# Normalizer of the linear-attention term taken in two halves, and four PSUM banks for its matmuls instead of two

## The diff under test

The Ln and Exp passes over `s2_zb` are each done in two halves of four heads, the first half right after the second pair of copies, the second after the fourth. The linear matmuls of the 8 heads rotate through banks 4, 5, 0, 1 instead of 4, 5; each waits for the add of four heads before it in place of two, and heads 2 and 3 also for the last copies out of banks 0 and 1. The multiply of a head waits for the half that holds it.

```diff
+            if hp % 2 == 1:
+                half = hp // 2
+                zbf = s2_zb[:, 4 * half:4 * half + 4, :].rearrange("p s t -> p (s t)")
+                W("scalar", (lambda zbf: lambda e: e.activation(zbf, zbf, AF.Ln, bias=s_con[:, 2:3]))(zbf),
+                  waits=[("act", zev[hp])], inc="act")
+                lnv = pl.val["act"]
+                W("scalar", (lambda zbf: lambda e: e.activation(zbf, zbf, AF.Exp, scale=s_con[:, 4:5]))(zbf),
+                  waits=[("act", lnv)], inc="act")
+                zdone[half] = pl.val["act"]
+
+        LBNK = (4, 5, 0, 1)
         for hh in range(H):
-            zb_ = hh % 2
+            zb_ = LBNK[hh % 4]
...
-                return e.matmul(bank(4 + zb_, 0, 512), s2_kvb[:, hh, :], s2_fq[:, hh, :],
+                return e.matmul(bank(zb_, 0, 512), s2_kvb[:, hh, :], s2_fq[:, hh, :],
                                 start=True, stop=True, skip_group_check=True)
-            W("tensor", lmm_fn, waits=[("dve", lown[hh - 2]) if hh >= 2 else ("dve", norm_done[4 * st + 3])], inc="pe")
+            lw = [("dve", lown[hh - 4]) if hh >= 4 else ("dve", norm_done[4 * st + 3])]
+            if 2 <= hh < 4:
+                lw.append(("act", zev[3]))
+            W("tensor", lmm_fn, waits=lw, inc="pe")
...
-            W("vector", lno_fn, waits=[("pe", lmm), ("act", zdone), ("dve", cadd_done),
+            W("vector", lno_fn, waits=[("pe", lmm), ("act", zdone[hh // 4]), ("dve", cadd_done),
                                        ("dve", lown.get(hh - 1, 0))], inc="dve")
```

More of the change, by code:

```diff
@@ L993, in build_nc @@
         zev = {}
+        zdone = [0, 0]
         for hp in range(4):
@@ L1012, in build_nc @@
             zev[hp] = pl.val["act"]
[L1014 to L1020, removed]
+            if hp % 2 == 1:
[8 more added lines that the diff above has]
+        LBNK = (4, 5, 0, 1)
         for hh in range(H):
-            zb_ = hh % 2
+            zb_ = LBNK[hh % 4]
             def lmm_fn(e, hh=hh, zb_=zb_):
-                return e.matmul(bank(4 + zb_, 0, 512), s2_kvb[:, hh, :], s2_fq[:, hh, :],
+                return e.matmul(bank(zb_, 0, 512), s2_kvb[:, hh, :], s2_fq[:, hh, :],
                                 start=True, stop=True, skip_group_check=True)
-            W("tensor", lmm_fn, waits=[("dve", lown[hh - 2]) if hh >= 2 else ("dve", norm_done[4 * st + 3])], inc="pe")
+            lw = [("dve", lown[hh - 4]) if hh >= 4 else ("dve", norm_done[4 * st + 3])]
+            if 2 <= hh < 4:
+                lw.append(("act", zev[3]))
+            W("tensor", lmm_fn, waits=lw, inc="pe")
             lmm = pl.val["pe"]
             def lno_fn(e, hh=hh, zb_=zb_):
-                cinc(e.tensor_tensor(s2_scr[:], bank(4 + zb_, 0, 512), s2_zb[:, hh, :], ALU.mult))
+                cinc(e.tensor_tensor(s2_scr[:], bank(zb_, 0, 512), s2_zb[:, hh, :], ALU.mult))
                 cwt(e)
                 return e.tensor_tensor(s2_h[:, hh, :], s2_h[:, hh, :], s2_scr[:], ALU.add)
-            W("vector", lno_fn, waits=[("pe", lmm), ("act", zdone), ("dve", cadd_done),
+            W("vector", lno_fn, waits=[("pe", lmm), ("act", zdone[hh // 4]), ("dve", cadd_done),
                                        ("dve", lown.get(hh - 1, 0))], inc="dve")
```

## The computation

```python
xn = _layernorm(x)
# attention part
q, k, v = split(xn @ Wqkv)                    # 8 heads
tele = softmax over 14 keys at offsets 0, 1, 2, 4 ... 4096 back
conv_h = causal depthwise convolution of v, 7 taps
fq = jax.nn.elu(qh) + 1.0
fk = jax.nn.elu(kh) + 1.0
kv = jnp.einsum('bhsd,bhse->bhde', fk, vh)    # sum over the whole sequence
z = jnp.einsum('bhsd,bhd->bhs', fq, fk.sum(2))
low = jnp.einsum('bhsd,bhde->bhse', fq, kv) / (z[..., None] + 1e-06)
h = (tele + conv_h + low)
attn = xn + h @ Wo
# feed-forward part
ffn = sigmoid(xr @ W_r.T) * (square(relu(xk @ W_k.T)) @ W_v.T)   # xr, xk: mixes of xn and xn shifted by one
y = x + attn + ffn
```

## Where the time went without the edit

| | |
|---|---|
| time before, median of 2 runs | 2165.92 us (2164.8 to 2167.05) |
| the profiled execution's own time | 2175.17 us |
| its span on the slowest core (core 3) | 2173.6 us |
| TensorE matmuls busy | 1433.6 us (66%) |
| VectorE busy | 1231.3 us (57%) |
| ScalarE busy | 739.9 us (34%) |
| chain of waits that ended last | PE 43%, DVE 17%, DMA 16%, ACT 11%, issue 11% |
| Ln pass L1015, 8 times | 29.7 us, 3707 ns each |
| Exp pass L1018, 8 times | 29.7 us, 3707 ns each |
| linear matmul L1026, idle of TensorE before it | 106.0 us, released by the VectorE add L1034 |

### One profiled run, no edit

One profiled execution on the slowest core, in us unless ns is written; L12 is line 12 of the kernel. 1 busy time (PEld: TensorE's weight loads), 2 busy tenths in 40 slices (PEclk: granted clock), 3 DMA queues, 4 the chain that ended last, 5 costly groups with the idle time before them and its releaser, 6 DMA issues.

```text
span 2173.6 us, 32445 instructions; the slowest of 8 cores (2136.6 to 2173.6 us)
## 1 busy us (share of the span) xinstructions
PE 1433.6 (66%) x10400; PEld 818.1 (38%) x10400; DVE 1231.3 (57%) x1968; ACT 739.9 (34%) x976; POOL 118.1 (5%) x137
## 2 busy tenths in 40 slices
PE   0088677787787867878788254647565666657484
PEld 0034333334343333433334131516262634436281
DVE  0267584884867848768476663636353453626263
ACT  0033242242422423324233132525353443526252
POOL 0001001010010110100101000000000000000000
PEclk9999888887897989978889566878787777878696
DMA  8610320413204122032120551415050504041321
GB/s 154 121 69 30 97 98 1 146 49 78 107 10 141 54 63 108 25 117 78 37 90 30 153 110 43 113 43 114 16 137 4 146 11 136 21 126 31 97 51 39
DMA packets 75228, 168.07 MB, mean 77 GB/s; under 512 B 38080, under 2 KB 38208, under 8 KB 69952
## 3 DMA queue, kind: packets, MB, share of 16 engines
q1 hardware_dynamic: 59632, 100.98, 16.7%
q0 software_dynamic: 15440, 65.02, 10.9%
HBM read 113.55 MB, written 67.11 MB: 83 GB/s over the span
## 4 chain that ended last, share of the span: by engine, by line
PE 43%; DVE 17%; DMA 16%; ACT 11%; issue 11%; SPq 1%; DVEq 1%; POOL 0%; ACTq 0%; POOLq 0%
DVE s_cv L281 6%; PE PS L540 6%; PE PS L597 5%; PE PS L568 5%; DMA s_vr<-vt_sp 4%; PE PS L466 4%; PE PS L894 3%; PE PS L1050 3%; DMA s_p<-p_sp 3%; PE PS L1053 3%; PE PS L627 2%; PE PS L943 2%; PE PS L898 2%; PE PS L946 2%; DMA s_wq<-wqkv 2%
## 5 line engine op out<-in xcount | busy, mean ns | idle before, releaser
L466 PE MATMUL PS<-s_xnfm,s_wq 128*128 128x512 bf16 x1536 | 380.4, 411 | 67.0 <-ACT s_vh L489 43.1
L281 DVE SCALAR_TENSOR_TENSOR s_cv<-s_vh,s_cw,s_cv 128x512 bf16<-128x512 bf16 x384 | 327.1, 852 | 43.7 <-DVE s_cv L281 4.1
L914 DVE RECIPROCAL s_rr<-PS 128x512 f32<-128x512 f32 x64 | 214.9, 3358 | 129.3 <-PE PS L898 129.2
L961 ACT ACTIVATE s_er<-PS,s_con 128x768 bf16<-128x768 f32 (+5 forms) x256 | 226.3, 887 | 166.6 <-PE PS L946 165.7
L466 PEld LDWEIGHTS PS<-s_xnfm,s_wq 128*128 128x128 bf16 x1536 | 157.8, 104 | 286.6 <-issue 132.9
L943 PE MATMUL PS<-s_q,s_kr 128*128 128x128 bf16 x1288 | 187.6, 231 | 102.7 <-DMA s_q<-q_sp 85.9
L946 PE MATMUL PS<-s_id,s_mlog 128*128 128x128 bf16 x1288 | 188.6, 232 | 0.1
L894 PE MATMUL PS<-s_er,s_vr 128*128 128x128 bf16 x1288 | 119.6, 226 | 91.0 <-ACT s_er L961 58.3
L943 PEld LDWEIGHTS PS<-s_q,s_kr 128*128 128x128 bf16 x1288 | 133.8, 104 | 109.9 <-issue 107.5
L946 PEld LDWEIGHTS PS<-s_id,s_mlog 128*128 128x128 bf16 x1288 | 134.3, 104 | 0.3 <-issue 0.3
L1089 DVE TENSOR_TENSOR s_p<-s_p,PS 128x1024 f32<-128x1024 f32 x32 | 37.8, 1218 | 167.7 <-PE PS L1076 167.5
(11 more groups left out here) (99 smaller groups left out, 1868.0 us busy)
## 6 DMA issues: line engine op xcount, KB each, us to landing
s_xa<-x SPq DMA_DIRECT2D x32, 512.0 KB, 4.5
s_xb<-x SPq DMA_DIRECT2D x32, 512.0 KB, 4.2
p_sp<-s_p POOLq DMA_DIRECT2D x32, 512.0 KB, 4.8
s_p<-p_sp SPq DMA_DIRECT2D x32, 512.0 KB, 10.0
y<-s_p SPq DMA_DIRECT2D x32, 512.0 KB, 3.5
q_sp<-s_qk POOLq DMA_DIRECT2D x8, 1024.0 KB, 4.2
k_sp<-s_qk POOLq DMA_DIRECT2D x8, 1024.0 KB, 4.3
vt_sp<-s_vt POOLq DMA_DIRECT2D x8, 1024.0 KB, 8.1
```

The source lines that it names most:

```text
L281: cinc(e.scalar_tensor_tensor(s1_cv[:, ch, :], src, s_cw[:, ch, j:j + 1], s1_cv[:, ch, :], ALU.mult, ALU.add))
L466: last = e.matmul(bank(bsel, 0, 512), s1_wq[:, kc, 128 * m:128 * (m + 1)], s1_xnfm[:, kc, 1:513], start=(kc == 0), stop=(kc == 7), skip_gr ...
L914: cinc(e.reciprocal(s2_rr[:, 512 * half:512 * half + 512], PS[:, 512 * (6 + half): 512 * (6 + half) + 512]))
L961: return e.activation(s2_er[:, eslot, 0:128 * n], src, AF.Exp, bias=s_con[:, 0:1], scale=s_con[:, 1:2])
```

## On the chip

Change in run time: -2.8%.

The changed kernel takes 2112.36 us (median of 13 runs) against 2174.27 us for the kernel before (10 runs, the two older ones among them); the ratio of the two is 0.9724, 95% interval 0.9694 to 0.9754. All ratios here leave out executions in which one die ran disturbed at a lower clock, so a ratio is not that of the two medians. The 2112.36 us lie in the range that was given (2092 to 2120 us). The ratio makes the gain some 60 us of the 2166 to 2174 us before (53 to 66 by its interval), against 62 us that were forecast; the difference of the medians, 61.9 us, comes closer to the forecast than these runs resolve.

A forecast was written before the change was run, and what follows sets the result against it. One serial chain at each second-sweep stage's end (z copies, Ln, Exp, eight multiply-add pairs, projection) was taken to set the time; an earlier first multiply and projection start save 7.5 to 8 us a stage, 62 over eight: 2104 us, range 2092 to 2120.

The forecast's parts named there:

- The split hardly moves the end of 1/z; what it moves is the first multiply: Last stage, second sweep: 1/z ends near 2133.0 us against 2133.63; head 0 is ready at about 2128.4, not 2133.80.
- Head 0 stands behind the last z matmuls on TensorE: Last stage, TensorE order: linear matmuls stand behind the last z matmuls, so head 0 is ready at about 2128.4 us.
- Eight pairs run without a break, the fifth just as half two arrives: VectorE, last stage: eight multiply-add pairs, 1.31 us each; last add ends near 2139.0 instead of 2144.29, 5.3 us earlier.
- The projection gains more, since its last linear matmul waits for the fourth and not the sixth add: TensorE, last stage: fourth add near 2133.7 us, so the first projection group starts about 2134.2 instead of 2142.18.
- All of it lies on the path, and what follows in the stage shifts with it: Stage end: 7.5 to 8 us a stage, all on the path; the loads behind shift too; eight stages give 62 us.
- The first group takes 5.0 us, the pace of before: First projection group on TensorE: it reaches its last pair at the pace of before, 5.0 us.
- Head 7 is ready about when TensorE gets to the last pair: First projection group, last stage: its last pair needs head 7 at 2139.0 us, about when TensorE gets there.
- The half pass, estimated at 1.92 us: ScalarE Ln or Exp over half the heads: 1.92 us, from 0.59 for 512 columns and 3.71 for 4096.
- The rival, a clock that stays low for the other 55 matmuls of the projection: Projection on TensorE: head waits keep the clock low, 13.8 us lost against 7.8 gained, 2214 us; slower: chance 0.02.
- The time itself, 2104 us: Whole kernel: 2104 us predicted, range 2092 to 2120; chance 0.87 of being faster by over 2%.

## Afterwards

### Why the prediction was right

The main cause, measured: two waits at the end of each stage of the second sweep were shortened, and they add. VectorE's first multiply no longer waits for 1/z of all eight heads, and the output projection no longer stands behind a linear matmul that waits for the sixth add. With the split of Ln and Exp alone the kernel took 0.9797 of the time before (0.9757 to 0.9837); with the four banks alone, 0.9888 (0.9849 to 0.9928); with both, 0.9724 (0.9694 to 0.9754). In the traces, ScalarE's second copy behind the first projection group comes 5.18, 2.38 and 7.67 us earlier in a stage, and eight stages of 7.67 make 61.4 us; the two profiled spans differ by 59.8 us, as the rest of the program took some 1.6 us longer.

- **The split hardly moves the end of 1/z; what it moves is the first multiply.** Right. 1/z was complete 12.24 us after the second copies before and 11.65 after, but the first multiply started at 7.02 instead of 12.36 (mean of the stages; forecast 7.0). With the passes still in halves and only this early start taken away, the kernel was back at 0.9898 of the time before (0.9828 to 0.9967): 3.0 us a stage gained in place of 7.67.
- **Head 0 stands behind the last z matmuls on TensorE.** Right, although the profile names a copy on ScalarE as the releaser. With two linear matmuls moved ahead of the last z pair the first multiply started at 4.41 us, at the end of the first Exp.
- **Eight pairs run without a break, the fifth just as half two arrives.** Right, and with 0.63 us to spare in the last stage: half two was done at 2080.68, the fifth multiply started at 2081.31 straight after the fourth head. The last add came 5.34 us earlier (forecast 5.3).
- **The projection gains more, since its last linear matmul waits for the fourth and not the sixth add.** Right: it started 7.99 us earlier (forecast 8.0). With the split but two banks it started 2.66 us later than with four, though VectorE's work was at the same place.
- **All of it lies on the path, and what follows in the stage shifts with it.** Right within what one profile of each kernel tells: the stretches between one stage's projection and the next stage's second z copies took 518.5 us in all before and 519.9 after.
- **The first group takes 5.0 us, the pace of before.** A little off, by 0.8 us in the last stage, where it took 5.8 us from first to last start (2081.73 to 2087.50): about 12 of the 16 matmuls ran at 0.6 us, the low level of the clock (1.2 GHz), before they went to 0.38 (2.4 GHz), where in the kernel before it was about 9; the granted clock over the group was 0.58 of the full one, against 0.66 before. Over the eight stages the loss is 0.32 us, the 7.99 of the start less the 7.67 of the copy. The Trainium skill ("TensorE: Matmul & The Clock Gate", section "Wait — 56ns, not 53.3ns?") gives 426.7 ns from start to start at 512 columns for the low level and 215.7 for the high one; the trace agrees, with 0.43 us between 2082.16 and 2081.73 and 0.22 between 2087.07 and 2086.85.
- **Head 7 is ready about when TensorE gets to the last pair.** Right, and closer than it looks: in seven stages the last pair did not wait, in one, where the clock had risen after about 6 matmuls, it waited 0.58 us for the last add. So an earlier rise of the clock had little more to give: in that stage the copy came at 18.78 us, 0.4 ahead of the mean.
- **The half pass, estimated at 1.92 us**, measured 2.00 (16 Ln and 16 Exp passes of 2048 columns). The estimate was drawn between a copy of 512 columns and a pass of 4096, two different kinds of instruction. The Trainium skill ("ScalarE: Activation LUTs", section "What ACT_TABLE_LOAD costs") gives about 280 ns plus 0.833 ns a column for an activation whose bias is a pointer operand, as that of the Ln is here; an estimate from it is 1.99 us for the half pass and 3.69 for the whole, and the rows agree with 2.00 and 3.71. The error of 0.16 us by the first Exp was mostly hidden by an overlap, told of below.
- **The rival, a clock that stays low for the other 55 matmuls of the projection**, did not come: the first matmul of the second group took 0.38 us, and from there the granted clock was 1.00. Only the 0.32 us above are of its kind. Its price of 13.8 us a stage was also too high: it took the difference of two records' lengths (0.63 and 0.38 us), but these overlap from one matmul to the next; the starts are 0.43 and 0.22 us apart, so 55 matmuls would have cost about 11.6 us.
- **The time itself, 2104 us**, was counted from the 2165.92 us of two early runs. The median over ten is 2174.27, and the one after is 2112.36. By the ratio the gain is some 60 us (53 to 66) against 62 forecast, so the size of the gain was right; that the medians differ by 61.9 us is in part luck.

### What to carry to other kernels

Where one engine waits idle for a whole-tile pass of another, halve the pass so that the consumer starts on the first half while the second is made; check in the sum that the second half arrives before the first is used up, or the gap only moves. Count from the instruction that stands in front of the next phase in an engine's program order, and from the wait that this one has: a last matmul that waited for the sixth add held the whole projection behind it, and two more PSUM banks were worth 2.4 us of 7.7 a stage though VectorE and ScalarE had as much to do as before. Such a term was worth its full size here because nothing else ran beside the chain, but the next bound lay close: with two linear matmuls moved ahead of the last z pair the first multiply came another 2.6 us earlier (7.02 to 4.41), and the copy behind the projection moved by only 0.8 (19.19 to 18.42).

### What the runs showed of the hardware that was not expected

- A copy on ScalarE starts before the Exp ahead of it has ended in the records (last stage of the changed kernel): 2073.12 against 2071.21 + 2.00 = 2073.21, so 0.09 us of the longer half pass did not count.
- When the clock of TensorE rises within the first projection group differs from stage to stage and kernel to kernel: in the last stage after about 12 matmuls in the changed kernel (0.59 us at 2086.42, then 0.38) and after about 6 with the split alone (0.48 us at 2106.28, then 0.38). In both, TensorE's matmuls were at 0.38 us ahead of the last z pair, the engine then sat idle for 4.56 us, and that pair ran at 0.6 us. Over the stages with the split alone, the time from the projection's start to the copy behind the group so varied from 5.35 to 6.97 us.
- The releaser that the profile names can be a coincidence: in the last stage of the changed kernel the copy of 2075.42 ended at 2076.01, just as the multiply started at 2076.00, while the linear matmul that held it had started at 2075.12. That the matmul held it shows in the kernel with two linear matmuls moved ahead, where the first multiply came 2.6 us earlier.
